# Masked self-attention of a small decoder: the mask of half of the heads moves from VectorE's weights to TensorE's scores

## The chip, the cores and the metric

The kernel runs on one core of one Trainium2 chip. The metric is the device time of one execution in microseconds (us), lower is better. Kernels are compared by the median over several runs on the same chip. The program is one launch for the whole model and its weights; everything between the loads and the final store stays in on-chip memory.

## The reference, cut to what matters

The model is a decoder of four layers (L0 to L3), each with a self-attention or something that stands in for it, a cross-attention and a feed-forward part, on an input of 8 sequences of 128 tokens of width 128. The change touches the self-attention of the last layer alone, a sparse causal attention with 16 heads of width 8:

```
mask = causal & ((cols >= rows - 31) | ((rows - cols) % 64 == 0))     # 128 x 128, the same for all heads
Q, K, V = split_heads(x @ Wq.T), split_heads(x @ Wk.T), split_heads(x @ Wv.T)
scores = einsum('bhqd,bhkd->bhqk', Q, K) * 8 ** -0.5
attn = softmax(where(mask, scores, -inf), axis=-1)
out = einsum('bhqk,bhkd->bhqd', attn, V)  ->  heads joined  ->  @ Wo.T
```

## The kernel before, in words

The model is a list of stages, written out one behind the other. All engines meet between stages (each stage is a block), and the layer norm and the output projection of an attention stand at the head of the next stage. `stacked_attention` is the stage of this case. It is used five times; only the call of L3's self-attention gives a `mask` (0 where a key is allowed, -1e30 elsewhere, queries on the partitions) and its counterpart `keep` (3e38 where allowed, 0 elsewhere, keys on the partitions). This use is called the masked stage below.

The stage goes through the 8 sequences (b = 0 to 7), and each of them in two halves of the heads (h = 0, 1; 8 heads each, 128 x 1024 numbers). The steps of one half:

- `scores(b, h)` (TensorE): the scores with queries on the partitions, in two banks of PSUM per half. In the masked stage an identity product puts the mask into both banks first (line 625, a pair of products with 512 columns each), and the 8 score products (line 632) accumulate on it.
- `largest(b, h)` (VectorE, line 942): the largest score of each query and head. GpSimd splits these into three bf16 parts (`split(b)`, lines 864 to 870, four instructions), TensorE turns them (`turn_peaks`, line 644), ScalarE copies them (`take_peaks`, line 772), and from b = 2 on SyncE's DMAs place them as rows beside the stacked queries.
- `turned(b, h)` (TensorE, line 665; for b < 2 also line 673): the same scores again with the keys on the partitions, less each query's largest one, into PSUM banks 4 and 5, which both halves use in turn. So `turned` waits for the exponential of the half before.
- `exponential(b, h)` (ScalarE, line 784): the weights `probsT`, in one instruction of 128 x 1024.
- `keep_allowed(b, h)` (VectorE, line 960), in the masked stage alone: `min(probsT, keep)` over the half, which sets the forbidden weights to 0. It adds to the semaphore `half_kept`.
- `weigh(b, h)` (TensorE, line 692, 16 products recorded per sequence-half as one group): values times weights, with the sum of the weights. It waits for `half_kept`.
- `take_sums(b)` (ScalarE, line 793), `turn_sums(b)` (TensorE, line 704), `normalise(b)` (VectorE, lines 987 and 989): the division by the sums.

Each engine runs its instructions in the order in which they are written, and waits on semaphores where another engine must be done. On TensorE a pass of the loop (`for b in range(1, B)`) is: `turned(b,0)`, `scores(b+3,0)`, `weigh(b-1,1)`, `turn_peaks(b+2)`, `turned(b,1)`, `scores(b+3,1)`, `turn_sums(b-1)`, `weigh(b,0)`. Scores are three sequences ahead, so passes 5 to 7 have none. On VectorE a pass is: `keep_allowed(b-1,1)`, `largest(b+3,0)`, `keep_allowed(b,0)`, `largest(b+3,1)`, `normalise(b-1)`.

Of the kernel before, what the change touches and what calls it, by code (L numbers as in the profile page):

```python
# [23 lines left out]
ALU = mybir.AluOpType  # L24
# [5 lines left out]
B, T, D = 8, 128, 128  # L30
H, HD = 16, 8
HH = H // 2
LAT, GROUPS = 32, 4
HB = B // 2
# [63 lines left out]
def build(nc, packs, x_dram, ctx_dram, out_dram):  # L98
    with ExitStack() as ctx:
        def sb(name, shape, dt=F32):  # L100
            return ctx.enter_context(nc.sbuf_tensor(name, shape, dt))

        def sem(name):
            return ctx.enter_context(nc.semaphore(name))
# [14 lines left out]
        def over_batches(table, n):  # L119

            return table.unsqueeze(1).broadcast_to([128, n, table.shape[1]])
# [19 lines left out]
        probsT = sb("probsT", [128, H, T])  # L141
# [6 lines left out]
        mask16 = sb("mask16", [128, T], BF16)  # L148
# [4 lines left out]
        ident16 = sb("ident16", [128, 128], BF16)  # L153
# [17 lines left out]
             "half_weighed", "ctx_made", "max_made", "rec_made", "biased_made"))  # L171

        (half_made, half_max, part_made, peaks_split, peaks_turned, peaks_copied, turned_made, turned_biased,
         half_probs, half_kept, half_summed, sums_inverted, results_made, sums_taken, sums_turned, sums_scaled, keys_stacked) = (
            sem(x) for x in (
                "half_made", "half_max", "part_made", "peaks_split", "peaks_turned", "peaks_copied", "turned_made",
                "turned_biased", "half_probs", "half_kept", "half_summed", "sums_inverted", "results_made",
                "sums_taken", "sums_turned", "sums_scaled", "keys_stacked"))
        queries_stacked = [sem(f"queries_stacked{h}") for h in range(2)]
        peaks_placed = [sem(f"peaks_placed{j}") for j in range(2)]  # L180
# [26 lines left out]
        def by_batch(n, m=1):  # L207

            return psum[:, n:n + m, :].rearrange("p k (b c) -> p (k b) c", c=128)
# [248 lines left out]
        def stacked_attention(pack, q, k, scale, q_b=None, k_b=None, wv=None, vb=None, ob=None, values=values,  # L458
# [5 lines left out]
            done = B * n  # L464
            done_biased, done_masked = B * stages_so_far["biased"], B * stages_so_far["masked"]
# [7 lines left out]
            direct = 2  # L473

            def placed(b):

                return 32 * (len(range(direct + (direct + b) % 2, B, 2)) * n + (b - direct) // 2 + 1)
# [11 lines left out]
                 vec=([*LN["vec"], *(["wclip", "wrec", "rows0", "rows1", "rows2", "rows3"] if prepare else []),  # L489
                      *(["bias16"] if bias is not None else []), "qrest0", "qmid0", "qlow0", "qhigh1", "qrest1", "qmid1", "qlow1", "clear",  # L490
                      *(["moved", "p0", "p1", "p2", "p3", "p4", "pclip", "p", "pinv", "vclip",
                         "z", "peak", "less0", "less1"] if prepare else [])] if early else
                      [*LN["vec"], "qrest0", "qmid0", "qlow0", "krest", "kmid", "qhigh1", "qrest1", "qmid1", "qlow1",
                       "mask16", *made, "ahead_k", "ahead_v0", "ahead_v1", "clear"]),
# [11 lines left out]
            def sums_bank(b):  # L506
                return 6 + b % 2 if grouped else 6
# [4 lines left out]
            def tile_of(stack, t, p, b, rows=stack_rows):  # L512
                return stack[TILE * t:TILE * t + rows, p, b]
# [37 lines left out]
            with nc.Block() as block:  # L551
# [22 lines left out]
                def _(pe):  # L574
# [72 lines left out]
                    def turned(b, h):  # L647

                        if h == 0 and b < direct:
                            pe.wait_ge(peaks_copied, done + b + 1)  # L650
                        elif h == 0:
                            pe.wait_ge(peaks_placed[b % 2], placed(b))
                        if b or h:
                            if bias is None:
                                pe.wait_ge(half_probs, 2 * (done + b) + h)
                            else:
                                pe.wait_ge(turned_biased, 2 * (done_biased + b) + h)
                        else:
                            pe.wait_ge(vec_done, V.after("clear"))
                            if prepare:  # L660
                                pe.wait_ge(act_done, A.after("mean"))
                        rows = stack_rows if b < direct else stack_rows + PARTS
                        for i in range(HB):
                            for t in range(2):
                                last = pe.matmul(by_batch(4 + t)[:, i],  # L665
                                                 tile_of(key_stack, t, HB * h + i, b, rows),
                                                 tile_of(query_stack, t, HB * h + i, b, rows),
                                                 start=b >= direct or i == 0, stop=b >= direct)
                        if b < direct:
                            for i in range(HB):  # L670
                                for t in range(2):
                                    tile, pair = slice(TILE * t, TILE * t + PARTS * HH), HB * h + i
                                    last = pe.matmul(by_batch(4 + t)[:, i],
                                                     peak_rows[tile, pair:pair + 1].broadcast_to([PARTS * HH, T]),
                                                     peaksT[tile, b % 2], start=False, stop=i == HB - 1)
                        last.then_inc(turned_made, 1)

                    def weigh(b, h):

                        if h == 0 and grouped:  # L680
                            if b >= 2:
                                pe.wait_ge(sums_taken, done + b - 1)
                            pe.wait_ge(peaks_copied, done + min(b + 3 if b else 2, B))
                        elif h == 0 and b:
                            pe.wait_ge(sums_taken, done + b)
                        if mask is None:
                            pe.wait_ge(half_probs, 2 * (done + b) + h + 1)
                        else:
                            pe.wait_ge(half_kept, 2 * (done_masked + b) + h + 1)
                        for t in range(2):  # L690
                            for i in range(HB):
                                last = pe.matmul(psum[LAT * i:LAT * i + 2 * (HD + 1), sums_bank(b), h * T:(h + 1) * T],  # L692
                                                 values[:, b, 2 * i + h if grouped else HB * h + i, (HD + 1) * t:(HD + 1) * (t + 2)],
                                                 probsT[:, HH * h + HB * t + i], start=t == 0, stop=t == 1)
                        last.then_inc(half_summed, 1)
# [180 lines left out]
                def _(vec):  # L876
# [76 lines left out]
                            in1=bias.rearrange("p (h k) -> p h k", k=T)[:, heads], op0=ALU.mult,  # L953
                            op1=ALU.add).then_inc(turned_biased, 1)

                    def keep_allowed(b, h):

                        vec.wait_ge(half_probs, 2 * (done + b) + h + 1)
                        here = probsT[:, HH * h:HH * h + HH]
                        vec.tensor_tensor(here, here, over_batches(keep, HH), ALU.min).then_inc(half_kept, 1)  # L960

                    def normalise_grouped(b):

# [109 lines left out]
                    for b in range(B):  # L1073
                        more = b + 3 < B
                        if bias is not None:
                            bias_turned(b, 0)
                        if b == 0:
                            largest(2, 0)
                        if mask is not None and b:
                            keep_allowed(b - 1, 1)  # L1080
                        if b and more:
                            largest(b + 3, 0)
                        if mask is not None:
                            keep_allowed(b, 0)
                        if bias is not None:
                            bias_turned(b, 1)
                        if b == 0:
                            largest(2, 1)
                            largest(3, 0)
                            largest(3, 1)  # L1090
                        elif more:
                            largest(b + 3, 1)
                        if b:
                            (normalise_grouped if grouped else normalise)(b - 1)
                        if prepare:
                            means(b)
                    if mask is not None:
                        keep_allowed(B - 1, 1)
                    (normalise_grouped if grouped else normalise)(B - 1)


# [1097 lines left out]
        def experts_ffn():  # L2199
# [34 lines left out]
            with nc.Block() as block:  # L2234
# [148 lines left out]
                def _(act):  # L2383
# [18 lines left out]
                    for u in range(3, len(order)):  # L2402
# [7 lines left out]
                              mask=W("L3", "sparse"), keep=W("L3", "keep")),  # L2410
# [173 lines left out]
```

## Time and profile before

| | us |
|---|---|
| median of 3 runs | 808.57 |
| lowest, highest | 807.09, 810.55 |
| the profiled execution's own time | 812.91 |
| its span, first to last instruction | 811.0 |

The mean clock granted to TensorE over the span was 0.786 of full speed. Over the whole span TensorE is busy for 72%, VectorE for 66%, ScalarE for 41% and GpSimd for 25%, but these are averages over a dozen stages with different limits. The masked stage's loop starts near 644 us with the first scores and ends at 693.94 us, when the last division is done: 6% of the span. What is decisive for the change is read in that stretch alone: in a timeline each row has its start, its duration (from the first to the end of the last of the grouped instructions), engine, line and operation, and in brackets how long the engine had been idle before it, with the instruction that released it.

### The profile page before, as it was taken

How to read it: one execution, taken by the hardware profiler on the slowest of the kernel's cores; microseconds unless marked ns; L12 is line 12 of the kernel's file. 1: busy time of each engine (PE TensorE's matmuls, PEld its weight loads, DVE VectorE, ACT ScalarE, POOL GpSimd, SP SyncE). 2: the span in 40 equal slices, each digit the busy share in tenths (PEclk: the TensorE clock that was granted, in tenths of full speed). 3: DMA queues.
4: the chain of work that ended last, by engine and by line, in shares of the span. 5: the costliest groups of instructions: out<-in, count | busy, mean ns of one | idle time of the engine just before them, and what ended most of it. 6: DMA issues, size and time to landing. Idle time of an engine off the chain costs nothing. (4 is left out here: it accounts for less than half of the span.)

```text
span 811.0 us, 14146 instructions
## 1 busy us (share of the span) xinstructions
PE 587.6 (72%) x5569; PEld 321.8 (40%) x5578; DVE 532.5 (66%) x1035; ACT 331.7 (41%) x540; POOL 199.2 (25%) x280
## 2 busy tenths in 40 slices
PE   5899979875482379756644588579996777788664
PEld 2265545543331335423333335343334434444423
DVE  4889958784778467688100057667666688679577
ACT  3136652474575124445233214643331145214435
POOL 1885631210115312012000002002662432111020
PEclk9899989688795596765555585979999998889685
DMA  9400111100001120000200020000000411020000
GB/s 361 210 1 0 41 44 48 34 4 1 0 0 51 31 79 5 3 1 26 58 2 2 2 61 22 3 1 1 1 0 6 153 44 49 11 70 4 2 1 26
DMA packets 20483, 29.57 MB, mean 36 GB/s; under 512 B 3330, under 2 KB 16706, under 8 KB 19778
## 3 DMA queue, kind: packets, MB, share of 16 engines
q1 hardware_dynamic: 15234, 23.96, 8.7%
q10 hardware_dynamic: 5184, 4.72, 1.9%
q8 instruction: 44, 0.72, 0.4%
q14 instruction: 21, 0.17, 0.1%
HBM read 11.56 MB, written 0.52 MB: 15 GB/s over the span
## 5 line engine op out<-in xcount | busy, mean ns | idle before, releaser
L942 DVE TENSOR_REDUCE stack_max<-psum 128x8 f32<-128x1024 f32 x80 | 94.9, 1215 | 37.5 <-PE psum L632 36.3
L784 ACT ACTIVATE probsT<-psum 128x1024 f32<-128x1024 f32 x64 | 65.7, 1026 | 42.2 <-PE psum L665 22.6
L328 PE MATMUL psum<-ident 128*128 128x512 bf16 x308 | 74.2, 399 | 5.7 <-PEq L2104 1.9
L864 POOL CAST peak_parts<-stack_max 128x16 bf16<-128x16 f32 x40 | 8.8, 221 | 238.4 <-DVE stack_max L942 238.4
L2142 PE MATMUL psum<-scratch,weights_L 128*32 128x8 f32 x1016 | 37.7, 212 | 37.0 <-ACT scratch L2184 37.0
L2345 PE MATMUL psum<-normedT_padded,weights_L 128*128 128x512 f32 x128 | 61.0, 619 | 0.1
L2110 DVE TENSOR_TENSOR residual<-residual,psum 128x1024 f32<-128x1024 f32 x1 | 1.2, 1221 | 78.0 <-PE psum L2155 78.0
L328 PEld LDWEIGHTS psum<-ident 128*128 128x128 bf16 x308 | 31.3, 103 | 46.6 <-issue 16.6
L665 PE MATMUL psum<-scratch 51*128 51x128 bf16 (+1 forms) x640 | 39.3, 256 | 14.4 <-ACT probsT L784 11.0
L347 POOL TENSOR_TENSOR residual<-residual,weights_L 128x1024 f32<-128x1024 f32 x7 | 15.9, 2272 | 126.3 <-DVE normed L312 87.7
L2142 PEld LDWEIGHTS psum<-scratch,weights_L 128*32 128x32 f32 x1016 | 25.7, 141 | 53.3 <-ACT scratch L2184 50.3
L2184 ACT ACTIVATE scratch<-psum 128x8 f32<-128x8 f32 x128 | 22.8, 178 | 58.9 <-PE psum L2142 56.1
L2325 POOL TENSOR_TENSOR scratch<-scratch 128x512 f32<-128x512 f32 x28 | 35.5, 1273 | 40.7 <-DVE scratch L2293 40.7
L632 PE MATMUL psum<-scratch 48*128 48x128 bf16 x640 | 37.4, 252 | 7.6 <-DVE stack_max L942 5.5
L1172 POOL TENSOR_TENSOR scratch<-scratch,weights_C 128x512 f32<-128x512 f32 x32 | 36.9, 1179 | 18.7 <-PE psum L1325 18.7
L692 PE MATMUL psum<-probsT,mean_values 128*18 128x128 f32 x768 | 38.4, 330 | 1.9 <-ACT probsT L784 1.6
L2394 ACT ACTIVATE scratch<-psum,weights_L 128x512 f32<-128x512 f32 x32 | 22.0, 687 | 41.2 <-PE psum L2345 41.2
L665 PEld LDWEIGHTS psum<-scratch 51*128 51x128 bf16 (+1 forms) x640 | 23.0, 109 | 31.1 <-issue 14.4
L2283 DVE SCALAR_TENSOR_TENSOR scratch<-psum,weights_L,scratch 128x512 f32<-128x512 f32 x32 | 23.8, 750 | 17.1 <-ACT scratch L2394 17.0
L632 PEld LDWEIGHTS psum<-scratch 48*128 48x128 bf16 x640 | 23.5, 110 | 28.4 <-issue 21.4
L2345 PEld LDWEIGHTS psum<-normedT_padded,weights_L 128*128 128x128 f32 x128 | 23.6, 195 | 27.3 <-issue 24.1
L1325 PE MATMUL psum<-scratch 128*128 128x512 f32 x64 | 33.7, 656 | 1.0 <-POOL scratch L1172 1.0
(369 smaller groups left out, 1265.2 us busy)
## 6 DMA issues: line engine op xcount, KB each, us to landing
scratch<-scratch SPq DMA_DIRECT2D x72, 64.0 KB
scratch<-scratch ACTq DMA_DIRECT2D x72, 64.0 KB
scratch<-scratch SPq DMA_DIRECT2D x28, 128.0 KB
weights_L<-in_L SPq DMA_DIRECT2D x1, 3160.0 KB, 19.5
weights_L<-in_L SPq DMA_DIRECT2D x1, 2561.0 KB, 25.1
weights_L<-in_L SPq DMA_DIRECT2D x1, 1958.0 KB, 13.6
weights_L<-in_L SPq DMA_DIRECT2D x1, 1476.0 KB, 6.9
scratch<-ternary_L SPq DMA_DIRECT2D x10, 128.0 KB
```

The lines of the kernel that those rows point to most:

```text
L328: pe.matmul(by_batch(n), ident16[:], over_batches(ident16[:], HB), start=True, stop=True)
L632: last = pe.matmul(by_batch(2 * h + t)[:, i], tile_of(query_stack, t, HB * h + i, b), tile_of(key_stack, t, HB * h + i, b), start=alone, s ...
L665: last = pe.matmul(by_batch(4 + t)[:, i], tile_of(key_stack, t, HB * h + i, b, rows), tile_of(query_stack, t, HB * h + i, b, rows), start= ...
L692: last = pe.matmul(psum[LAT * i:LAT * i + 2 * (HD + 1), sums_bank(b), h * T:(h + 1) * T], values[:, b, 2 * i + h if grouped else HB * h + ...
L784: act.activation(flat(probsT[:, heads]), banks(4, 2) if bias is None else flat(biased_scores[:, heads]), ACT.Exp, scale=scale if bias is N ...
L942: vec.tensor_reduce(out, psum[:, 2 * h:2 * h + 2, :].rearrange("p t (i k) -> p t i k", k=T), AXIS_X, ALU.max).then_inc(half_max, 1)
L1172: last = pool.tensor_tensor(k_heads[:, 4 * g:4 * g + 4], k_rot[:, g, b:b + 1].broadcast_to([128, 4, T]), W("C", "latent_mask").unsqueeze(2 ...
L1325: last = pe.matmul(bank(quad), q_mapped[:, quad, b], k_heads[:, 4 * quad:4 * quad + 4], start=True, stop=True)
L2142: last = pe.matmul(banks(2, 2)[32 * j:32 * j + 32, t * B:(t + 1) * B], W("L2", "wh", 32 * j, 32), states[:, t - 1], start=False, stop=True ...
L2283: stt(out=gated[u % 3], in0=by_batch(2 * (u % 3)), scalar=W("L2", "experts_b", 4 * e + c, 1), in1=sig[u % 3], op0=ALU.add, op1=ALU.mult).t ...
L2325: pool.tensor_tensor(total_at, total_at, part[u % 3], ALU.add).then_inc(pool_done, G.step(f"a{u}"))
L2345: last = pe.matmul(bank(2 * (u % 3) + j), W("L2", "experts", at, 128), half(normedT, h), start=True, stop=True)
```

## The change: what it does

In the masked stage the second half of the heads (h = 1) no longer passes through `keep_allowed`. Instead `turned(b, 1)` starts with a pair of products of 512 columns (weights: the bf16 mask, moving: the identity, four times side by side), which put the mask, turned so that keys are on the partitions, into banks 4 and 5, and the score products accumulate on it. `weigh(b, 1)` waits for the exponential alone. The first half keeps VectorE's minimum, whose semaphore now counts one per sequence.

```diff
                         rows = stack_rows if b < direct else stack_rows + PARTS
+                        by_product = mask is not None and h == 1
+                        if by_product:
+                            for t in range(2):
+                                pe.matmul(by_batch(4 + t), mask16[:], over_batches(ident16[:], HB), start=True, stop=False)
                         for i in range(HB):
                             for t in range(2):
                                 last = pe.matmul(by_batch(4 + t)[:, i],
                                                  tile_of(key_stack, t, HB * h + i, b, rows),
                                                  tile_of(query_stack, t, HB * h + i, b, rows),
-                                                 start=b >= direct or i == 0, stop=b >= direct)
+                                                 start=not by_product and (b >= direct or i == 0),
+                                                 stop=b >= direct and (not by_product or i == HB - 1))
...
-                        if mask is None:
+                        if mask is None or h == 1:
                             pe.wait_ge(half_probs, 2 * (done + b) + h + 1)
                         else:
-                            pe.wait_ge(half_kept, 2 * (done_masked + b) + h + 1)
+                            pe.wait_ge(first_half_kept, done_masked + b + 1)
...
-                    def keep_allowed(b, h):
-
-                        vec.wait_ge(half_probs, 2 * (done + b) + h + 1)
-                        here = probsT[:, HH * h:HH * h + HH]
-                        vec.tensor_tensor(here, here, over_batches(keep, HH), ALU.min).then_inc(half_kept, 1)
+                    def keep_allowed(b):
+
+                        vec.wait_ge(half_probs, 2 * (done + b) + 1)
+                        here = probsT[:, 0:HH]
+                        vec.tensor_tensor(here, here, over_batches(keep, HH), ALU.min).then_inc(first_half_kept, 1)
...
-                        if mask is not None and b:
-                            keep_allowed(b - 1, 1)
                         if b and more:
                             largest(b + 3, 0)
                         if mask is not None:
-                            keep_allowed(b, 0)
+                            keep_allowed(b)
...
-                    if mask is not None:
-                        keep_allowed(B - 1, 1)
```

TensorE's order in the loop, from `weigh(2, 1)` to `weigh(3, 1)`, before (line 692 is `weigh`, 644 `turn_peaks`, 665 `turned`, 625 and 632 `scores`, 704 `turn_sums`):

```order
L692 MATMUL psum<-probsT,values 18x128 x8
L644 MATMUL psum<-ident,peak_parts 128x128
L665 MATMUL psum<-scratch 128x128 x8
L625 MATMUL psum<-mask,ident 128x512 x2
L632 MATMUL psum<-scratch 128x128 x8
L704 MATMUL psum<-weights_C,scratch 128x128 x2
L692 MATMUL psum<-probsT,values 18x128 x8
L665 MATMUL psum<-scratch 128x128 x8
L625 MATMUL psum<-mask,ident 128x512 x2
L632 MATMUL psum<-scratch 128x128 x8
L692 MATMUL psum<-probsT,values 18x128 x8
```

And the same piece now (the lines have moved: 697 is `weigh`, 669 `turned`, 709 `turn_sums`):

```order
L697 MATMUL psum<-probsT,values 18x128 x8
L644 MATMUL psum<-ident,peak_parts 128x128
L666 MATMUL psum<-ident,mask 128x512 x2
L669 MATMUL psum<-scratch 128x128 x8
L625 MATMUL psum<-mask,ident 128x512 x2
L632 MATMUL psum<-scratch 128x128 x8
L709 MATMUL psum<-weights_C,scratch 128x128 x2
L697 MATMUL psum<-probsT,values 18x128 x8
L669 MATMUL psum<-scratch 128x128 x8
L625 MATMUL psum<-mask,ident 128x512 x2
L632 MATMUL psum<-scratch 128x128 x8
```

One pair of 512 columns (line 666) stands between `turn_peaks` and the second half's `turned`; all else keeps its place. VectorE's order in the same passes, before (960 is `keep_allowed`, 942 `largest`, 987 and 989 `normalise`):

```order
L960 TENSOR_TENSOR probsT<-probsT,weights_L 128x1024 [waits half_probs]
L942 TENSOR_REDUCE stack_max<-psum 128x2x4 [waits peaks_split,half_made]
L987 RECIPROCAL row_rec<-psum 128x16 [waits results_made,sums_turned]
L989 TENSOR_TENSOR normed<-psum,row_rec 128x128 [waits sums_inverted]
L960 TENSOR_TENSOR probsT<-probsT,weights_L 128x1024 [waits half_probs]
L942 TENSOR_REDUCE stack_max<-psum 128x2x4 [waits peaks_split,half_made]
L960 TENSOR_TENSOR probsT<-probsT,weights_L 128x1024 [waits half_probs]
L942 TENSOR_REDUCE stack_max<-psum 128x2x4 [waits peaks_split,half_made]
L987 RECIPROCAL row_rec<-psum 128x16 [waits results_made,sums_turned]
L989 TENSOR_TENSOR normed<-psum,row_rec 128x128 [waits sums_inverted]
L960 TENSOR_TENSOR probsT<-probsT,weights_L 128x1024 [waits half_probs]
```

And now (965 is `keep_allowed`, 992 and 994 `normalise`):

```order
L947 TENSOR_REDUCE stack_max<-psum 128x2x4 [waits peaks_split,half_made]
L965 TENSOR_TENSOR probsT<-probsT,weights_L 128x1024 [waits half_probs]
L947 TENSOR_REDUCE stack_max<-psum 128x2x4 [waits peaks_split,half_made]
L992 RECIPROCAL row_rec<-psum 128x16 [waits results_made,sums_turned]
L994 TENSOR_TENSOR normed<-psum,row_rec 128x128 [waits sums_inverted]
L947 TENSOR_REDUCE stack_max<-psum 128x2x4 [waits peaks_split,half_made]
L965 TENSOR_TENSOR probsT<-probsT,weights_L 128x1024 [waits half_probs]
L947 TENSOR_REDUCE stack_max<-psum 128x2x4 [waits peaks_split,half_made]
L992 RECIPROCAL row_rec<-psum 128x16 [waits results_made,sums_turned]
```

Of the two minima per sequence one is left, between the two `largest`.

## Rows read from the trace of the kernel before

**Rows 1.** Busy time in 5 us stretches; us, then busy us by engine, PEclk.

```profile
655.00:660.00 5.00, 3.47 (x68) 1.88 (x68) 5.00 (x5) 1.18 (x2) 2.19 (x7) 1.00 0.01 2
...
670.00:675.00 5.00, 4.15 (x75) 2.12 (x73) 4.97 (x7) 2.46 (x4) 1.71 (x4) 1.00 0.20 58
675.00:680.00 5.00, 3.12 (x60) 1.62 (x58) 4.97 (x7) 2.49 (x4) 2.19 (x4) 1.00 0.18 55
...
684.00:686.00 2.00, 2.00 (x30) 1.01 (x26) 1.41 (x2) 1.19 (x2) 0.00 (x0) 0.50 0.39 122
```

**Rows 2.** The instructions of line 960 and who waited for them.

```profile
L960 DVE TENSOR_TENSOR probsT<-probsT,weights_L x16: 1207/1216/1232, 652.1 to 690.2; 128x1024 f32<-128x1024 f32 x16
...
  PE psum L692: 8.3, 10
```

**Rows 3.** Timeline at the loop's start: start us, duration us, engine, line, [idle before].

```profile
653.38 0.63 PE L692 MATMUL psum<-probsT,values 128*18 128x128 f32 x16 [0.60 <-DVE probsT L960]
...
654.52 0.20 POOL L864 CAST peak_parts<-stack_max 128x16 bf16<-128x16 f32 x1 [3.57 <-DVE stack_max L942]
...
654.92 2.36 DVE L942 TENSOR_REDUCE stack_max<-psum 128x8 f32<-128x1024 f32 x2 [0.46 <-PE psum L632]
...
657.19 1.22 DVE L960 TENSOR_TENSOR probsT<-probsT,weights_L 128x1024 f32<-128x1024 f32 x1
...
657.34 1.12 POOL L864 CAST peak_parts<-stack_max 128x16 bf16<-128x16 f32 x1 [1.76 <-DVE stack_max L942]
...
658.46 0.63 PE L692 MATMUL psum<-probsT,values 128*18 128x128 f32 x16 [1.24 <-DVE probsT L960]
...
659.38 0.23 PE L644 MATMUL psum<-ident,peak_parts 128*128 128x128 bf16 x1 [0.29 <-POOL peak_parts L870]
```

**Rows 4.** Timeline of a pass in the steady part, 669 to 675 us.

```profile
669.13 0.63 PE L692 MATMUL psum<-probsT,values 128*18 128x128 f32 x16 [0.85 <-DVE probsT L960]
...
669.86 0.40 PE L665 MATMUL psum<-scratch 51*128 51x128 bf16 x8
...
670.19 0.60 PE L625 MATMUL psum<-mask,ident 128*128 128x512 bf16 x2
...
670.39 1.04 ACT L784 ACTIVATE probsT<-psum 128x1024 f32<-128x1024 f32 x1
...
670.73 0.40 PE L632 MATMUL psum<-scratch 48*128 48x128 bf16 x8
...
671.06 0.44 PE L704 MATMUL psum<-weights_C,scratch 128*128 128x128 f32 x2
...
671.49 0.63 PE L692 MATMUL psum<-probsT,values 128*18 128x128 f32 x16
...
672.88 1.23 DVE L960 TENSOR_TENSOR probsT<-probsT,weights_L 128x1024 f32<-128x1024 f32 x1
...
674.17 0.63 PE L692 MATMUL psum<-probsT,values 128*18 128x128 f32 x16 [0.85 <-DVE probsT L960]
```

**Rows 5.** Timeline of the last passes, 679 to 694 us.

```profile
679.21 0.63 PE L692 MATMUL psum<-probsT,values 128*18 128x128 f32 x16 [1.72 <-DVE probsT L960]
...
680.43 0.23 PE L644 MATMUL psum<-ident,peak_parts 128*128 128x128 bf16 x1 [0.58 <-POOL peak_parts L870]
...
681.12 1.04 ACT L784 ACTIVATE probsT<-psum 128x1024 f32<-128x1024 f32 x1
...
682.31 0.61 PE L665 MATMUL psum<-scratch 51*128 51x128 bf16 x8
...
683.53 1.06 PE L692 MATMUL psum<-probsT,values 128*18 128x128 f32 x16 [0.62 <-DVE probsT L960]
...
691.50 0.63 PE L692 MATMUL psum<-probsT,values 128*18 128x128 f32 x16 [1.09 <-DVE probsT L960]
...
693.65 0.29 DVE L989 TENSOR_TENSOR normed<-psum,row_rec 128x128 f32<-128x128 f32 x1
```

**Rows 6.** Timeline of TensorE in the next stage, a mask-sized pair at the lower clock.

```profile
723.50 1.03 PE L628 MATMUL psum<-contextT,ident 128*128 128x512 bf16 x2
```

More of the change, by code:

```diff
@@ L173, in build @@
         (half_made, half_max, part_made, peaks_split, peaks_turned, peaks_copied, turned_made, turned_biased,
-         half_probs, half_kept, half_summed, sums_inverted, results_made, sums_taken, sums_turned, sums_scaled, keys_stacked) = (
+         half_probs, first_half_kept, half_summed, sums_inverted, results_made, sums_taken, sums_turned, sums_scaled, keys_stacked) = (
             sem(x) for x in (
                 "half_made", "half_max", "part_made", "peaks_split", "peaks_turned", "peaks_copied", "turned_made",
-                "turned_biased", "half_probs", "half_kept", "half_summed", "sums_inverted", "results_made",
+                "turned_biased", "half_probs", "first_half_kept", "half_summed", "sums_inverted", "results_made",
                 "sums_taken", "sums_turned", "sums_scaled", "keys_stacked"))
```

## The prediction

> **What bounds the stage now.** I read the stretches of busy time first, then the group of the instruction that goes, then the timeline. In the steady part of the masked stage VectorE is busy for 4.97 of 5 us and TensorE for 4.15, at full clock [rows 1]. VectorE's pass is two `largest` and two minima with a short division, and takes 674.17 - 669.13 = 5.04 us, the distance of two equal TensorE rows [rows 4]. The minimum is 1.22 us each, 16 of them, and TensorE's `weigh` idled 8.3 us in all for it, in 10 places [rows 2]. So here VectorE sets the pace and TensorE stands once per pass, for 0.85 us, before `weigh(b,1)` [rows 4]. That wait is a queueing wait: the exponential of the half was done at 670.39 + 1.04 = 671.43, but its minimum got its turn on VectorE at 672.88 [rows 4]. In the last three passes there are no scores and no `largest`: there the chain through exponential, minimum and `weigh` is what counts, and it ran partly at a granted clock of 0.50, the lower level of 1.2 GHz [rows 1, 5].
>
> **What goes.** Eight minima of 1.22 us leave VectorE, 9.8 us of its busy time. In the steady pass its work falls to about 5.04 - 1.2 = 3.8 us.
>
> **What comes.** Eight pairs of 512-column products. The same kind of pair (line 625) starts at 670.19 and the next products at 670.73: 0.54 us a pair at full clock [rows 4]; at the lower clock a pair was recorded with 1.03 us against 0.60, so I take 0.97 from start to start [rows 6, 4]. The new pair itself is not in the trace (the mask is its weights here and the identity streams); its shapes are those of line 625, so 0.54 is the value I take, with 0 (all eight hidden in waits) and 0.97 as the ends: 4.3 us gained more, or 3.4 less. That is 8 x 0.54 = 4.3 us of TensorE work. It can't overlap the exponential before it, since both use banks 4 and 5: the pair stands behind the wait for `exponential(b,0)`, and behind it in TensorE's queue are `turned(b,1)`, the scores, `turn_sums` and `weigh(b,0)`, and `exponential(b,1)` waits for it too.
>
> **The sum, place by place, at full clock.**
> - First pair, in front of `turned(0,1)`: TensorE idled 0.60 us before `weigh(0,0)` [rows 3], which hides 0.54. Without that cover it would cost 0.5.
> - `weigh(0,1)` no longer waits: it goes at 658.46 - 1.24 = 657.22.
> - Next on TensorE is `turn_peaks(3)`, and here GpSimd is late. The second `largest` ends at 654.92 + 2.36 = 657.28. GpSimd's split then took until 659.38, but its first cast lasted 1.12 us instead of 0.20, exactly while the minimum ran (657.19 to 658.41) [rows 3]. With that minimum gone the split takes 659.38 - 657.34 - 0.92 = 1.12 us, and `turn_peaks(3)` goes at 658.46 instead of 659.38. With its own 0.16 and the pair, `turned(1,1)` starts at 659.16. It was at 659.54 (0.16 behind 659.38).
> - From there to `weigh(1,1)` TensorE's work is what it was, plus the second half's next wait gone: two half-groups of `turned` (0.66, direct passes), scores 0.87, `turn_sums` 0.37 to 0.43, `weigh` 0.57, `turned` 0.33, scores 0.87: 3.7 us, so 662.85.
> - Steady pass: TensorE now bounds. Its work from row to row: `weigh` and `turn_peaks` 0.73 (669.13 to 669.86), `turned` 0.33, mask pair 0.54, scores 0.33, `turn_sums` 0.43, then `weigh` 0.57, `turned` 0.33, mask and scores 0.87: 4.13; with the new pair 4.67 [rows 4]. VectorE's 3.8 fits below it. So a pass gains only 5.04 - 4.67 = 0.37, and `weigh(3,1)` comes at 662.85 + 2 x 4.67 = 672.2, against 674.17: 2.0 earlier.
> - The pass with no scores of its own at its end: 4.67 - 0.87 = 3.8, `weigh(4,1)` at 676.0 against 679.21 [rows 5].
> - `turn_peaks(7)` waits for GpSimd again: last scores start at 672.2 + 2.14 = 674.3, plus 0.40, `largest` 1.21, split 1.12: 677.1, against 680.43 [rows 5]. With 0.16 and the pair, `turned(5,1)` at 677.8 against 680.59.
> - Last passes: a cycle is now `turned` to exponential 0.44, exponential 1.02, hand-over 0.15 (681.12 + 1.04 to 682.31 [rows 5]), twice, plus the pair: 2 x 1.61 + 0.54 = 3.76. Before it is `weigh` 0.57, `turned` 0.44, exponential 1.02, minimum 1.23 and 0.1 between them, 3.35 at full clock, and (691.50 - 683.53) / 2 = 3.99 measured with most of it at the lower clock [rows 5]. So here the pair costs more than the minimum did, by 0.4 a pass; what still is won is the last minimum and the slow clock. `turned(7,1)` at 677.8 + 7.5 = 685.3, `weigh(7,1)` 1.61 later at 686.9, and as before 2.44 us to the end (691.50 to 693.94): 689.35.
>
> The stage ends 693.94 - 689.35 = 4.6 us earlier. What follows is the next block, whose first instructions wait for this end; nothing there changes. On the profiled execution's own 812.91 that is 808.3. The runs shown have a median of 808.57, 4.3 below the profiled one, so they may have lost less to the clock. Of my 4.6, 1.3 (two cycles of 3.99 instead of 3.35) is clock that the tail lost. I keep 4.4 and say 804.2.
>
> **The clock.** In 675 to 680 TensorE was busy for 3.12 of 5 us, and then fell to 0.50; in 655 to 660 it was busy for 3.47 of 5 and stayed at 1.00 [rows 1]. The new tail has per cycle of 3.76 us some 2.8 us of products, 74%, above both. Therefore I take full clock for it. The Trainium skill, "TensorE: Matmul & The Clock Gate", Part 1, says that the default state is throttled and activity releases it; by that rule more products and fewer waits speak for the full clock too, and the sum would stay 804.2, where the row's bare level (0.50 in the tail) would give 805.6. The trace agrees so far as the less busy stretch is the one that fell.
>
> **The split.** The cast that took 1.12 for 0.20 [rows 3] shows GpSimd held up by VectorE's minimum. The Trainium skill, "SBUF — State Buffer", "Who interferes with whom", states this: a VectorE instruction with two SBUF inputs contends with a GpSimd instruction that reads SBUF, and `tensor_reduce` never does. By it `split` falls beside a minimum less often; had the casts stayed long, two places of the sum would be 0.9 later each and the whole about 1.0 smaller, 805.2.
>
> **Rivals.**
> 1. The tail runs at the lower clock as before. A cycle is then 2 x (0.66 + 1.02 + 0.17) + 0.97 = 4.67 instead of 3.76. Over one and a half to two and a half cycles this costs 1.4 to 2.4 of the gain: 805.6 to 806.6. For it: the tail did so before, and the last minima's waits remain. Against: the busy shares above.
> 2. Slower: the lower clock falls into the loop that TensorE now bounds. At half rate a pass is two `weigh` of 1.0, three mask pairs of 0.97, four groups of 0.54, and 0.8 for the rest: 7.9 us, against 5.04 now and 4.67 at full clock. A low stretch of 7 us there costs 2.9 (gain 1.7, 806.9); it decides from about two such stretches on, where the gain is gone; all of the loop low costs four passes x 3.2 and gives 804.2 + 13 = 817. Against it: 1.00 in all rows of the loop, with TensorE now busier.
> 3. The stages behind give it back. The clock changes level several times behind the stage, and shifting the program by 4 us moves where that hits. A low stretch like the tail's cost 1.3 there; I allow 2 to 3 either way, 801.5 to 807.
> 4. The change doesn't do what it says: `weigh(b,1)` would wait for something else just as long. The exponential is done 1.45 us before the minimum starts [rows 4], so only little of it can come back: within 1 us of 808.57.
>
> **Chances.** Forecast (full clock in the tail) 0.60, with its own range 802.0 to 806.5; rival 1 0.20; rival 2 0.08, half of it beyond the point where it is slower; rival 3 as a full loss of the gain 0.08; rival 4 0.04. The range for 8 in 10 is 800.6 to 808.3: it takes in rivals 1 and 4 and the mild end of 2, and leaves out the ends of the pair's cost, for which no row speaks. A change under 0.5%, 4.0 us, can't be told from none here, and the forecast stands just beyond: a bit over two thirds of the forecast's own chance and little of the others is faster, 0.48; slower is half of rival 2 and a part of rival 3, 0.07; the rest, 0.45, is within 0.5%.
>
> **What would show it.** Right: passes of 4.6 to 4.7 us with TensorE at 4.9 of 5 busy and no wait before `weigh(b,1)`; VectorE with about 1.2 us idle per pass, released by TensorE; `turn_peaks(3)` and `(7)` waiting for GpSimd with casts of 0.2; tail cycles near 3.8 at full clock; the stage ending 4 to 5 us earlier. Wrong: a granted clock under 1.00 before 680 us; passes near 5; tail cycles of 4.6; or a stage that is 4 us shorter while the whole isn't.

## The result: 0.91% faster, and the profile after

The changed kernel takes 801.15 us (median of 6 runs, 800.12 to 803.53) against 809.17 us (6 runs, 806.26 to 811.57): ratio 0.9909, 95% interval 0.988 to 0.9937, which is 7.4 us of before's time, with 5.1 to 9.7 as its interval (the two medians lie 8.0 apart). So the change is faster, and the result lies inside the range (800.6 to 808.3), but 3 us below the 804.2 I named, and also just outside the 802.0 to 806.5 that I gave the forecast with a full clock in the tail. A second series of it gave 0.9921 (0.9892 to 0.9949).

The profiled execution took 800.12 us (span 798.2), the one of before 812.91. Part of that distance is not the stage's: the masked loop started at 640.16 us in it and at 644.25 in before's, with the same instructions ahead, and in a second profile of the changed kernel at 644.78. The granted clock of the stretches ahead differs as well (in 160 to 180 us it is 0.91 in the first profile of the changed kernel, 0.74 in the second and 0.75 in before's). So I count the stage from its first mask product to the end of its last division: 49.69 us before (644.25 to 693.94), 43.89 after, 43.90 in the second profile. That is -5.8 us.

Busy time in the same kind of stretches as [rows 1]; each row has its length in us, then the busy time of TensorE, weight loads, VectorE, ScalarE and GpSimd, and then the granted clock:

```profile
655.00:660.00 5.00, 5.00 (x90) 2.60 (x89) 3.49 (x6) 3.03 (x6) 0.83 (x4) 1.00 0.29 79
...
670.00:675.00 5.00, 4.10 (x83) 2.29 (x87) 3.48 (x7) 2.77 (x5) 0.83 (x4) 1.00 0.20 59
675.00:680.00 5.00, 3.68 (x71) 1.95 (x70) 1.99 (x4) 3.58 (x5) 0.00 (x0) 1.00 0.20 59
...
684.00:686.00 2.00, 1.34 (x10) 1.13 (x11) 0.05 (x1) 0.91 (x2) 0.00 (x0) 1.00 0.00 0
```

From 655 to 670 us TensorE is busy all of the time and VectorE for 3.5 to 4.6 of 5, and the clock stays at 1.00 through the last passes (the tail) and behind them, where [rows 1] had 0.50. Line 965 (before 960) now stands eight times.

The loop's start, to set beside [rows 3]: `weigh(0,1)` has no wait, GpSimd's first cast takes 0.20 us (as do all eight of them now), and then comes `turn_peaks(3)`, which does wait for GpSimd:

```profile
653.06 0.63 PE L697 MATMUL psum<-probsT,values 128*18 128x128 f32 x16
...
653.25 0.20 POOL L869 CAST peak_parts<-stack_max 128x16 bf16<-128x16 f32 x1 [1.64 <-DVE stack_max L947]
...
654.36 0.23 PE L644 MATMUL psum<-ident,peak_parts 128*128 128x128 bf16 x1 [0.67 <-POOL peak_parts L875]
```

A steady pass on TensorE, for [rows 4]: `weigh(2,1)` to `weigh(3,1)` is 667.56 - 663.08 = 4.48 us, nothing waits, and the new pair (line 666) takes 0.52.

```profile
663.08 0.63 PE L697 MATMUL psum<-probsT,values 128*18 128x128 f32 x16
...
663.65 0.23 PE L644 MATMUL psum<-ident,peak_parts 128*128 128x128 bf16 x1
663.72 0.59 PE L666 MATMUL psum<-ident,mask 128*128 128x512 bf16 x2
664.24 0.40 PE L669 MATMUL psum<-scratch 51*128 51x128 bf16 x8
...
665.44 0.44 PE L709 MATMUL psum<-weights_C,scratch 128*128 128x128 f32 x2
665.80 0.63 PE L697 MATMUL psum<-probsT,values 128*18 128x128 f32 x16
...
667.56 0.63 PE L697 MATMUL psum<-probsT,values 128*18 128x128 f32 x16
```

VectorE in the next pass: what it waits for now is TensorE's scores, and the minimum follows `largest` directly.

```profile
667.68 1.23 DVE L947 TENSOR_REDUCE stack_max<-psum 128x8 f32<-128x1024 f32 x1 [0.41 <-PE psum L632]
668.82 1.22 DVE L965 TENSOR_TENSOR probsT<-probsT,weights_L 128x1024 f32<-128x1024 f32 x1
```

The last passes, for [rows 5]: `turned(5,1)`, `(6,1)` and `(7,1)` at 673.02, 676.68 and 680.35, so 3.67 us a cycle, and in each the pair waits 0.55 us for the exponential.

```profile
672.43 0.23 PE L644 MATMUL psum<-ident,peak_parts 128*128 128x128 bf16 x1 [0.62 <-POOL peak_parts L875]
...
673.02 0.40 PE L669 MATMUL psum<-scratch 51*128 51x128 bf16 x8
...
676.15 0.60 PE L666 MATMUL psum<-ident,mask 128*128 128x512 bf16 x2 [0.55 <-ACT probsT L789]
676.68 0.40 PE L669 MATMUL psum<-scratch 51*128 51x128 bf16 x8
...
680.35 0.40 PE L669 MATMUL psum<-scratch 51*128 51x128 bf16 x8
```

Behind the stage, the output projection of the attention (lines 236 and 245), before:

```profile
694.26 1.94 PE L236 MATMUL psum<-weights_C,normed 128*128 128x128 f32 x8 [0.94 <-PEq L551]
...
696.07 3.51 PE L245 MATMUL psum<-weights_L,scratch 128*128 128x128 f32 x16
```

and after:

```profile
684.37 1.07 PE L236 MATMUL psum<-weights_C,normed 128*128 128x128 f32 x8 [0.94 <-PEq L551]
685.73 2.05 PE L245 MATMUL psum<-weights_L,scratch 128*128 128x128 f32 x16 [0.29 <-ACT scratch L266]
```

The same products take 1.94 + 3.51 us in one, at a granted clock of 0.50, and 1.07 + 2.05 in the other, at 1.00. From the last division to VectorE's first addition of the result it is 4.32 us before and 2.94 after. That is 1.4 us more gained, so stage and projection together give 7.2 us. This agrees with the 7.4 of the totals, but the 7.2 comes from one profile of each kernel, and the interval of the 7.4 is 5.1 to 9.7.

### The profile page after: what moved, and what is told of

It is laid out like the page before. It is cut to its first block and busy times, and to the rows that moved or that the text cites. A ratio compares the mean times of both kernels' runs of the same rounds, so it can differ in the third digit from the quotient of the medians.

```text
span 798.2 us, 14170 instructions
## 1 busy us (share of the span) xinstructions
PE 581.8 (73%) x5585; PEld 318.1 (40%) x5594; DVE 523.2 (66%) x1027; ACT 331.7 (42%) x540; POOL 193.2 (24%) x280
## 5 line engine op out<-in xcount | busy, mean ns | idle before, releaser
L328 PE MATMUL psum<-ident 128*128 128x512 bf16 x308 | 77.2, 411 | 5.7 <-PEq L2105 1.9
L669 PE MATMUL psum<-scratch 51*128 51x128 bf16 (+1 forms) x640 | 36.5, 242 | 17.1 <-ACT probsT L789 13.6
```

The lines of the kernel that those rows point to most:

```text
L328: pe.matmul(by_batch(n), ident16[:], over_batches(ident16[:], HB), start=True, stop=True)
L669: last = pe.matmul(by_batch(4 + t)[:, i], tile_of(key_stack, t, HB * h + i, b, rows), tile_of(query_stack, t, HB * h + i, b, rows), start= ...
```

## The experiments

Stage times are from one profile each, as above; "pass" is the distance of two `weigh(b,1)` in the steady part, and "projection" the time from the last division to VectorE's first addition of the projected result. Ratios are against before on the same chip.

| kernel | pass | stage | projection | ratio (95%) |
|---|---|---|---|---|
| before | 5.04 | 49.69 | 4.32 | 1 |
| changed | 4.48 | 43.89 | 2.94 | 0.9909 (0.988 to 0.9937) |
| changed, again | 4.48 | 43.90 | 2.94 | 0.9921 (0.9892 to 0.9949) |
| no pair | 4.38 | 42.32 | 2.94 | 0.99 (0.986 to 0.9939) |
| before + pair | 5.38 | 51.79 | 4.32 | 1.0 (0.997 to 1.0031) |
| both by product | 5.02 | 47.37 | 4.02 | 0.9973 (0.994 to 1.0006) |
| before + fillers | 5.04 | 48.36 | 2.95 | 0.9972 (0.9945 to 1.0) |
| first half by product | 4.95 | 47.66 | 4.16 | 0.9992 (0.9967 to 1.0017) |
| other banks | 4.48 | 43.55 | 2.94 | 0.9905 (0.9871 to 0.9938) |
| turned sooner | 4.48 | 43.02 | 3.87 | 0.9911 (0.9875 to 0.9947) |

**The change without its pairs.** The second half of the heads is not masked in its weights at all in this version.

```diff
-                        by_product = mask is not None and h == 1
+                        by_product = False
```

> The changed kernel without its eight pairs of mask products: the second half of the heads is not masked at all in its weights (that part of the computation is left out). It measures what the pairs cost by themselves. Theory (TensorE bounds the steady pass and the pair stands in the tail's chain): a steady pass is 4.48 less a pair of 0.52, about 3.96 us, a tail cycle 3.67 less 0.53, about 3.1 to 3.2 us; from the loop's first score product to its last division 43.89 - 8 x 0.5 + what is hidden (first pair, and turn_peaks still waits for GpSimd in two places) = 40.2 to 41.2 us; against the kernel before -8 to -9 us in the stage. Rival (the clock paid for part of the gain; fewer products let it fall): tail or projection at 0.50, stage 41.5 to 43 us and the projection 1.4 us longer.

This was a miss: the stage is 42.32 us, only 1.6 under the changed kernel, and a pass takes 4.38 instead of 3.96. TensorE has idle time again, and it is a wait for the minimum:

```profile
664.35 0.63 PE L697 MATMUL psum<-probsT,values 128*18 128x128 f32 x16 [0.26 <-DVE probsT L965]
664.91 0.40 PE L669 MATMUL psum<-scratch 51*128 51x128 bf16 x8
...
668.72 0.63 PE L697 MATMUL psum<-probsT,values 128*18 128x128 f32 x16 [0.26 <-DVE probsT L965]
```

VectorE in the pass before:

```profile
661.85 1.22 DVE L947 TENSOR_REDUCE stack_max<-psum 128x8 f32<-128x1024 f32 x1 [0.39 <-PE psum L632]
...
662.99 1.22 DVE L965 TENSOR_TENSOR probsT<-probsT,weights_L 128x1024 f32<-128x1024 f32 x1
```

`largest` waits for TensorE (0.39), and the minimum is queued behind it. These rows close a loop, a chain of instructions in which each waits for the one before or is queued behind it, and which leads from an instruction to the same one a pass later: `largest` to minimum 1.14 (661.85 to 662.99), minimum 1.22 and hand-over 0.14 (to 664.35), `weigh(b,0)` 0.56, `turned` 0.33, the scores' 0.94, hand-over 0.04: 4.37 us. The changed kernel's TensorE work, 4.48, lies just above that loop, so there a pair is worth 0.1 a pass. In the tail too the first half's minimum holds TensorE up (0.58 us before `weigh(6,0)` and `weigh(7,0)`), and a cycle is 3.4 to 3.5 us where I expected 3.1 to 3.2. The clock stayed at 1.00, against the rival. The total is no better than the changed kernel's; 1.6 us is less than these runs tell apart.

**Before with the pairs added.**

```diff
+                        by_product = mask is not None and h == 1
+                        if by_product:
+                            for t in range(2):
+                                pe.matmul(by_batch(4 + t), mask16[:], over_batches(ident16[:], HB), start=True, stop=False)
```

> The kernel before with the eight pairs of mask products added and all sixteen minima kept. Theory: in the steady passes VectorE bounds (5.04 us) and TensorE's 0.85 us of idle time takes the pair: passes stay 5.04 to 5.1. In the tail the pair lies in the chain: +0.5 per cycle for three cycles at equal clock, so the stage is 49.7 + 1 to 1.6 us, less 1.3 if the tail now stays at full clock (TensorE is busier). Total within 0.3% of before. Rival (the pair costs its 0.52 us in every pass, whoever bounds): passes of 5.5 us, stage 53 us or more, +0.5%.

The result lies between the two: 5.38 us a pass. TensorE's idle time was to hide the pair and hid a third of it. TensorE's rows of this kernel (`weigh(3,1)`, `weigh(4,1)`):

```profile
670.99 0.63 PE L697 MATMUL psum<-probsT,values 128*18 128x128 f32 x16 [0.83 <-DVE probsT L965]
...
676.37 0.63 PE L697 MATMUL psum<-probsT,values 128*18 128x128 f32 x16 [1.70 <-DVE probsT L965]
```

and VectorE's (the last row holds two minima, and the first of them is the one that `weigh(4,1)` waits for):

```profile
673.45 1.23 DVE L947 TENSOR_REDUCE stack_max<-psum 128x8 f32<-128x1024 f32 x1 [0.25 <-PE psum L632]
...
675.08 2.37 DVE L965 TENSOR_TENSOR probsT<-probsT,weights_L 128x1024 f32<-128x1024 f32 x2
```

VectorE now waits 0.25 for scores, in a second loop: `weigh(b,1)` 0.56, `turn_peaks` 0.07, pair 0.52, `turned` 0.33, scores 0.94 and hand-over 0.04 (to 673.45), `largest`, division and minimum to 676.37: 5.38. Take the pair out (0.52, while `turn_peaks` grows back by 0.09) and it is 4.95, 0.09 under VectorE's own 5.04. So most of the 0.85 us of idle time before `weigh` [rows 4] was not free time. The stage's +2.10 us is not taken at equal clock: here the clock was at 0.50 from 678 to 681 us, at the tail's start, and at 1.00 in the rest of the stage until its last microsecond.

**The mirror.** The first half is masked by product, and the second half by the minimum, which takes its old place on VectorE ahead of the first `largest`. Both engines have the same instructions as in the changed kernel (the diff leaves out the changed waits and the last call):

```diff
-                        by_product = mask is not None and h == 1
+                        by_product = mask is not None and h == 0
...
-                        here = probsT[:, 0:HH]
+                        here = probsT[:, HH:H]
...
+                        if mask is not None and b:
+                            keep_allowed(b - 1)
```

> The mirror of the change: the first half of the heads is masked by products, VectorE keeps the second half's minimum, at its old place. Both engines have exactly the work of the changed kernel. Theory A (a loop through both engines sets the pass, and the second half's minimum is in it): weigh(b,1) 0.56, turn_peaks 0.16, turned 0.33, mask and scores 0.94, hand-over 0.04, largest(b+4,1) 1.14, division 0.49, minimum 1.23, hand-over 0.06, together 4.95 us a pass, hardly less than before's 5.04; stage 47.5 to 49 us and total within 0.4% of before. Theory B, the one of my prediction (the pass is the larger of the two engines' own work): passes of 4.48 us as in the changed kernel, stage 44 to 45 us, total -0.7% or more.

Theory A holds to the hundredth: 668.77 - 663.82 = 4.95.

```profile
663.82 0.63 PE L697 MATMUL psum<-probsT,values 128*18 128x128 f32 x16 [0.29 <-DVE probsT L965]
...
668.77 0.63 PE L697 MATMUL psum<-probsT,values 128*18 128x128 f32 x16 [0.29 <-DVE probsT L965]
```

```profile
665.85 1.22 DVE L947 TENSOR_REDUCE stack_max<-psum 128x8 f32<-128x1024 f32 x1 [0.95 <-PE psum L632]
...
667.48 1.23 DVE L965 TENSOR_TENSOR probsT<-probsT,weights_L 128x1024 f32<-128x1024 f32 x1
```

VectorE idles for 0.95 us and TensorE for 0.29 in every pass, and the pass is longer than either engine's work: the loop through the second half's minimum bounds. The stage is 2.0 us shorter than before's, but its tail ran at a clock of 1.00; against the version with fillers below, whose tail did so too, it is 0.7. No gain can be told in the total (0.9992).

**Both halves by product.**

```diff
-                        by_product = mask is not None and h == 1
+                        by_product = mask is not None
...
-                        if mask is None or h == 1:
+                        if True:
```

> The changed kernel taken further: the first half of the heads is masked by products too, VectorE has no minimum left. Theory (TensorE already bounds): a steady pass is 4.48 + 0.52 = 5.0 us, a tail cycle 3.67 + 0.54 = 4.2 us (two pairs and two exponentials in the chain), the last passes' weigh(b,0) loses its wait but that is off the chain. Stage 43.9 + 4 to 5 us = 48 to 49 us: nearly all of the gain is gone, total +0.4 to +0.6% against the changed kernel, within 0.3% of before (-0.3%). Rival (VectorE's minimum still sets the pace somewhere): passes at or under 4.6 us and a stage under 45 us.

Passes (5.02 us) and tail cycles (4.19) came as expected. The stage, 47.37 us, is a little under the 48 to 49 I had expected. The total, 0.9973, lies within 0.3% of before.

**Before with fillers in the tail.** These are identity products into a free bank, put ahead of the waits. The diff shows the 14 in the loop; 4 more stand before the last `weigh` and 2 behind it. That is 20, not the 24 that the expectation names:

```diff
+                        if mask is not None and b >= 5:
+                            pe.wait_ge(half_max, 2 * (done + B))
+                            keep_busy(pe, 0, 6 if b == 5 else 4)
                         weigh(b - 1, 1)
```

> The kernel before with 24 filler products of 512 columns in its last three passes, put where TensorE waits for the minimum. It asks how much of the 7 us is the clock alone: in before's profile 682.1 to 688.8 and the projection behind the stage ran at 0.50, in the changed kernel's both at 1.00. If the clock is a cause of its own, tail cycles fall from 3.99 to about 3.4 us and the projection's two groups from 1.94 and 3.51 us to 1.07 and 2.05: the stage 1.3 us shorter, 1.4 more behind it, total -0.2 to -0.35%. Rival (fillers get in the way, or the level comes from elsewhere): no change or up to +1 us.

So the clock is a cause of its own. It stayed at 1.00, and from `weigh(5,1)` to `weigh(7,1)` a tail cycle takes (690.79 - 683.94) / 2 = 3.43 us instead of 3.99:

```profile
683.94 0.63 PE L692 MATMUL psum<-probsT,values 128*18 128x128 f32 x16
...
690.79 0.63 PE L692 MATMUL psum<-probsT,values 128*18 128x128 f32 x16 [0.21 <-DVE probsT L967]
```

The stage takes 48.36 us (-1.33), and the projection runs at full clock:

```profile
693.29 1.06 PE L236 MATMUL psum<-weights_C,normed 128*128 128x128 f32 x8 [0.94 <-PEq L551]
...
694.65 2.05 PE L245 MATMUL psum<-weights_L,scratch 128*128 128x128 f32 x16 [0.29 <-ACT scratch L266]
```

That is -2.7 us by the profiles and -0.28% (2.3 us) in the total, whose interval just reaches no change. Set beside this version the changed kernel's stage is 4.5 us shorter at the same clock: that part is the move of the mask by itself.

**The changed kernel again.**

> The changed kernel once more, as the one to set the others beside on the same chip. Stage 43.9 us with passes of 4.48 us; the projection behind it at full clock as in the first profile if that follows from the busier tail, at 0.50 if it was luck. Total -0.7 to -1.1% against before.

Stage, passes and projection repeat to 0.01 us; what differs between the two profiled executions lies elsewhere.

**Other banks in the tail.** In the last three passes the second half's turned scores go to banks 0 and 1, and `turned` waits for one exponential less (that part is not shown):

```diff
+                        home = 0 if mask is not None and b >= 5 and h == 1 else 4
...
-                                pe.matmul(by_batch(4 + t), mask16[:], over_batches(ident16[:], HB), start=True, stop=False)
+                                pe.matmul(by_batch(home + t), mask16[:], over_batches(ident16[:], HB), start=True, stop=False)
```

> The changed kernel, with the second half's turned scores of the last three passes (b = 5 to 7) in banks 0 and 1, which the last scores have left free, so that turned(b,0) no longer waits for exponential(b-1,1), and the mask pair of turned(b,1) no longer for exponential(b,0). Theory (the tail is a chain through the two banks that the halves share): the chain left is exponential(b-1,1) 1.02, weigh 0.57, pair and turned 0.87, and some 0.25 of hand-overs, 2.7 us a cycle instead of 3.67; from turned(5,1) on, stage 43.9 - 2 to 2.5 = 41.4 to 42 us. Total -0.25% against the changed kernel, about the least that five rounds can show; -1.1 to -1.2% against before. Rival (the chain through the first half's minimum and weigh(b,0) is as long, or fewer waits move the clock): cycle 3.3 us or more, stage over 43 us.

The rival came true: 3.43 us a cycle, stage 43.55. The chain through the shared banks is gone, and one through the first half's minimum takes its place: `weigh(b,0)` waits for the minimum, and `turned(b+1,0)` is queued behind `weigh`.

```profile
673.84 0.63 PE L701 MATMUL psum<-probsT,values 128*18 128x128 f32 x16 [0.40 <-DVE probsT L969]
...
677.28 0.63 PE L701 MATMUL psum<-probsT,values 128*18 128x128 f32 x16 [0.65 <-DVE probsT L969]
677.84 0.40 PE L673 MATMUL psum<-scratch 51*128 51x128 bf16 x8
```

**And `turned(b+1,0)` ahead of `weigh(b,0)` there.**

```diff
+                        if mask is not None and 5 <= b < B - 1:
+                            turned(b + 1, 0)
                         weigh(b, 0)
```

> The kernel with the other banks in the last three passes, and in them turned(b+1,0) put ahead of weigh(b,0) on TensorE. Theory (what was left in that tail is the loop exponential(b,0) 1.02, minimum 1.23, weigh 0.57, turned 0.44 and 0.17 of hand-overs, 3.43 us a cycle, because turned(b+1,0) is queued behind a weigh that waits for the minimum): without turned in it the loop is exponential, minimum, weigh and hand-overs, 3.0 us, now held by probsT, which exponential(b+1,0) overwrites. Two cycles less 0.43: stage 43.55 - 0.9 = 42.7 us; total within noise of the version with the other banks alone, -0.9 to -1.2% against before. Rival (some other loop, through the second half, is at the same length): cycle stays 3.3 to 3.4 us.

A cycle takes 3.18 us and the stage 43.02. The rows show the loop that I had named, exponential, minimum, `weigh` and the next exponential:

```profile
678.88 1.02 ACT L796 ACTIVATE probsT<-psum 128x1024 f32<-128x1024 f32 x1 [0.46 <-PE psum L701]
679.94 1.23 DVE L972 TENSOR_TENSOR probsT<-probsT,weights_L 128x1024 f32<-128x1024 f32 x1 [1.46 <-ACT probsT L796]
681.31 1.07 PE L701 MATMUL psum<-probsT,values 128*18 128x128 f32 x32 [0.32 <-DVE probsT L972]
...
682.06 1.02 ACT L796 ACTIVATE probsT<-psum 128x1024 f32<-128x1024 f32 x1 [0.92 <-PE psum L701]
```

From `weigh` to the next exponential it is 0.75 us, some 0.2 more than I had counted. Both versions have a shorter stage than the changed kernel (0.35 and 0.88 us); their totals can't be told from it. The second one also loses its gain at once: its projection ran partly at a clock of 0.50 (0.66 in 688 to 690 us, 0.50 in 690 to 692) and took 3.87 us instead of 2.94.

## Why the prediction was right, and where its reasons were not

- *Direction and most terms held.* `weigh(0,1)`, counted from the loop's start, came 1.31 us sooner (1.24 forecast), `turn_peaks(3)` 0.93 (0.92), because GpSimd's casts fell to 0.20. The first pair was hidden as forecast: `weigh(0,0)` goes 649.29 - 640.16 = 9.13 us after the loop's start, and before it was 653.38 - 644.25 = 9.13. The tail cycle was 3.67 (3.76).

```profile
647.09 0.61 PE L666 MATMUL psum<-ident,mask 128*128 128x512 bf16 x2
...
649.29 0.63 PE L697 MATMUL psum<-probsT,values 128*18 128x128 f32 x16
```

- *Steady pass*: the forecast was 4.67, and 4.48 was measured in each of the steady passes, below the 4.6 to 4.7 that I had named as the sign of being right. I had added a row that contained a short wait: `turn_sums` to `weigh(b,0)` was 0.43 in [rows 4] and is 0.36 now. And `turn_peaks` takes 0.07 in front of the pair, 0.16 in front of `turned`. VectorE's idle time is 0.41 us a pass, not the 1.2 I had named. Behind the last `turned` I had copied 2.44 us from rows at the lower clock in part (`turn_sums` took 0.69 there and takes 0.44 now): from `turned(7,1)` to the end it is 684.05 - 680.35 = 3.70 us, where I had 4.05. These places and the tail cycles make the stage gain 5.8 instead of 4.6.
- *"What follows is the next block; nothing there changes"*: this step failed. The instructions are the same, but their clock is not, and that is 1.4 us. I had it as a gain or loss of either sign in rival 3, not as a term. The fillers show that a busier tail alone brings 1.3 in the stage and 1.4 behind it.
- *"VectorE sets the pace" and "TensorE now bounds"*: these gave nearly right numbers from half a reason, namely that a pass is the larger of the two engines' work. That this came close for the changed kernel is partly luck: the same reasoning forecast 4.48 for the mirror and 3.96 without the pairs, and missed both (4.95 and 4.38). 5.04 and 4.48 are engine-bound, but loops of 4.95 (second half) and 4.37 (first half) through both engines lie just below. The change takes the minimum out of the longer loop; the mirror, equal in work, leaves it there and shows no gain in the total. (The mirror differs in two ways, the half and the minimum's place in VectorE's queue; no run parts the two.) I never asked which half. And idle time as a cover held for the first pair only: where I expected the same of the steady pass (before with the pairs added), it covered 0.2 of 0.52 us.
- *Where the gain is from*: removing the minima without putting the pairs in gives -7.37 us of stage, and the pairs then cost +1.57; together -5.8. Added to before they cost +2.10, at another clock. By the fillers some 1.3 of the 5.8 is the tail's clock and 4.5 the move itself (I had 1.3 and 3.3), and the projection adds 1.4: of 7.2 us in all, 2.7 go with the clock.
- *Open*: when the clock falls. My argument from busy shares came true for the tail, but it doesn't carry over to the projection. Both by product has more products than the changed kernel, and its projection ran partly low (1.63 + 3.11 us); so did that of the mirror and of the version turned sooner. Without the pairs there are fewer products, and it stayed at 1.00. One profile each doesn't settle what decides it. Nor do the totals rank the four fastest kernels.

## What to carry to other kernels

Before moving work between two engines, close every loop that passes through both (from an instruction round to the same one a pass later) and sum it. In all versions here the steady pass was the longest of these loops and of each engine's own work, and idle time inside a loop hid little. Which of two equal instructions goes can be worth most of the gain. And look at the granted clock in and behind the stage that is shortened: here the same products of the projection took 3.1 us at one level and 5.5 at the other.

## What I had not expected of the hardware

A single 128-column product followed by a 512-column pair is left after 0.07 us (663.65 to 663.72), followed by the short products after 0.16 (669.70 to 669.86 in before's trace). And the same instructions ahead of the stage ended at 640.16 us in one profile of the changed kernel and at 644.78 in another, with another granted clock on the way, while the stage itself repeated to 0.01 us: in these two the difference of the totals, 4.8 us, is made almost wholly ahead of the stage.
